# A mixture-of-experts layer: routing in steps of 2, 2 and 4 token groups, a fourth PSUM bank, and output units evicted by ScalarE

## The chip, the core and the metric

The kernel runs on one core of one Trainium2 chip, as one launch. The metric is the device time of a launch in microseconds; the lower, the better. Engine names in the profile: PE is TensorE's matrix multiply and PEld its weight load, DVE is VectorE, ACT is ScalarE, POOL is GpSimd, SP is SyncE, which here only issues DMAs (SPq).

## What is computed

The reference is a chain of two layers over 16 x 256 = 4096 tokens of 256 values. The first (a recurrence of 256 steps, then an expert layer) isn't touched. The second begins with a mixture of one shared and eight routed experts, and that is where the change lies:

```
shared_out = (silu(x @ sw1.T) * (x @ sw3.T)) @ sw2.T        # hidden 512
s          = sigmoid(x @ router_w.T + t_bias)               # 8 scores a token
topk       = the two largest of s + router_bias
gates      = s[topk] / sum(s[topk])
routed_out = sum over topk of gate * (gelu(x @ rw1[e].T) @ rw2[e].T)   # hidden 128
out        = (shared_out + routed_out) / 3
```

A quantised feed-forward layer of hidden width 1024 follows; its scales need the maximum over all of `out`, so nothing of it starts before the last token of the mixture.

## The kernel before, in words

**Tokens and units.** The 4096 tokens are 32 tiles of 128, or 8 groups of 4 tiles (512 tokens). Every product is split into three half-precision products of high and low parts (`split_matmul`, matmuls on L709 of the profile). Work of the shared expert is cut into 96 *units* (`UNIT`, `first_layer`, `output_unit`): for each group eight first-layer units (`w` = 0 to 7, alternately a piece of `sw1` and of `sw3`; 6 matmuls of 512 columns each) and four output units (one tile of 128 tokens each, 12 matmuls of 256 columns). The output units of a group come two units later than its last first-layer unit. For an even first-layer unit ScalarE makes a tanh (L866) and VectorE multiplies (L1051); for an odd one VectorE multiplies (L1058); then ScalarE makes the high part (`hi_part`, L857) and VectorE the low part (`lo_part`, L1034) for the output units. An output unit's result is scaled into `y` by VectorE (L1047), for the last group by ScalarE (L875). Units share three PSUM banks (`BANKS`, `unit_bank`): unit v waits until unit v - 3 has been read.

**Input.** A group's input must be split and transposed before anything uses it: ScalarE makes the high part (`input_hi`, L839), VectorE the low part (`input_lo`, L1029, two instructions a group), TensorE transposes each into PSUM bank 0 or 1 (`transposes`, L722), ScalarE copies each out (`input_T`, L850).

**Routing.** It goes in `STEPS_M` = 4 steps of two groups. In a step TensorE computes the scores (`router`), and VectorE goes through `MIX_OPS` = 32 small operations (`mix_route_op`, L951 to L1012), one waiting for the other; ScalarE makes the sigmoid between operations 0 and 1 (L892). Operation 14 gives `m16_m`, the marks of chosen experts; from them TensorE counts ranks (`mix_ranks`, L739 and L741), which operation 28 needs. Operation 31 gives the row numbers `mslot_of`. The running offsets `base` pass from step to step. Units are placed between: `STEP_AT` = (0, 6, 15, 27, 41) gives each step its units. In steps 1 to 3 VectorE evicts one unit after operation 0, one after 8, one after 14, and the step's other units after operation 31; only then does it make the low parts of the next groups. So the instruction order of every engine is fixed by hand; an engine that waits holds up all that is behind it.

**Scatter.** For each group, `mixture_pool` has POOL scatter 4 tiles x 2 choices = 8 times 128 rows to `mrows` in memory (L1398). It needs the step's operation 31.

**Tiles.** The routed experts work on 39 slot tiles (`SLOT_TILES`; 32 of 256 rows, 7 of 128). After step 2 (groups 0 to 5), `early_table_op` works out expert and place of the first 16 tiles (`EARLY`) from `base`; the rest follow in `late_tables`. SP then waits for the scatters of groups 0 to 5 and loads rows (L1866) and weights (L1873) tile by tile, up to four ahead (`ROW_BUFS`); at tile 2 (`PADS_AT`) it issues 8 loads of padding rows (L1851). Only tile 16 and later wait for groups 6 and 7. For tile n TensorE transposes tile n + 1 (L799), does the first product of n, then the units of `tile_units(n)`, then the second product of n - 1. Two units a tile go up to n = 6, one after that, none in the last; 10 units (`TAIL_UNIT`) follow the tiles. Results are scattered by POOL (L1406), loaded back by SP (L1897) and added to `y` by VectorE (L1160, L1161).

The bank rule and the unit placement before:

```
def unit_bank(v):
    return 8 - BANKS + v % BANKS
upto = lambda n: min(STEP_AT[STEPS_M] + min(2 * n, n + 7), TAIL_UNIT)
```

## Time and profile before

| what | us |
|---|---|
| median of three runs | 1167.83 (1167.16 to 1171.23) |
| the profiled execution, its own time | 1169.48 |
| its span in the profile | 1167.7 |
| TensorE busy / weight loads | 984.9 / 769.3 |
| VectorE busy | 820.3 |
| ScalarE busy | 539.1 |
| POOL busy | 368.6 |

The span is what the profile sees between first and last instruction; the 1.8 us to the execution's own time lie around it. The times of all instructions below are counted from the start of the span. The mixture stage runs from about 767 us (last expert tile of the first layer) to 1051 us (last combination). In a timeline row, what stands in square brackets is the idle time of that engine just before the instruction, and what ended it. Matmuls are pipelined; a group of them with "x24" is one row with its first start and its whole extent.

### The profile page before, as it was taken

The numbers are of one execution on the slowest core, as the hardware profiler recorded it, in microseconds if no ns is written. First come the engines' busy times: TensorE is split into PE (matmuls) and PEld (weight loads), VectorE is DVE, ScalarE is ACT, GpSimd is POOL, SyncE is SP. The second block draws the span as 40 slices with busy tenths as digits, with TensorE's granted clock in tenths as the row PEclk, the third lists the DMA queues.
The fourth block names the chain that finished last, engine by engine and source line by source line (L and its number), as shares of the span: only waits on it lengthen the run. The fifth ranks groups of instructions, "written<-read, shape, count | busy, mean of one in ns | idle before, by whom it ended". The sixth has DMA issues, their size and how long they took to land.

```text
span 1167.7 us, 30237 instructions
## 1 busy us (share of the span) xinstructions
PE 984.9 (84%) x9856; PEld 769.3 (66%) x9868; DVE 820.3 (70%) x2889; ACT 539.1 (46%) x1742; POOL 368.6 (32%) x414
## 2 busy tenths in 40 slices
PE   6777777877776999999999999965779999917897
PEld 5565665656564888888888888743446778613355
DVE  5676776767776769896556556537566877798887
ACT  4555555555555333333333333453324666504376
POOL 1001121121122657534333333216645466502000
PEclk9999999999999999999999999978789999968999
DMA  8223232333232559645444334374246688670024
GB/s 244 91 64 101 78 114 75 100 89 99 84 99 77 128 99 194 120 88 72 60 67 65 58 63 57 60 218 159 84 122 202 199 267 257 197 255 0 1 37 108
DMA packets 124997, 132.94 MB, mean 114 GB/s; under 512 B 57890, under 2 KB 104099, under 8 KB 124675
## 3 DMA queue, kind: packets, MB, share of 16 engines
q1 hardware_dynamic: 103746, 91.49, 29.1%
q0 software_dynamic: 21120, 39.77, 14.8%
q8 instruction: 74, 1.21, 0.4%
q14 instruction: 57, 0.46, 0.1%
HBM read 73.50 MB, written 56.87 MB: 112 GB/s over the span
## 4 chain that ended last, share of the span: by engine, by line
PE 67%; DVE 16%; ACT 9%; issue 4%; DMA 3%; SPq 0%; DVEq 0%; POOLq 0%
PE ps L1469 16%; PE ps L1479 15%; PE ps L709 14%; PE ps L2109 8%; DVE ps L2036 6%; PE ps L2114 5%; ACT work L1960 4%; ACT ps L1955 4%; DVE imax L1319 2%; DVE W L1160 2%; PE ps L2079 2%; PE ps L1228 2%; PE ps L1233 1%; PE ps L1199 1%; PE ps L799 1%
## 5 line engine op out<-in xcount | busy, mean ns | idle before, releaser
L1498 ACT ACTIVATE lane<-ps,b_now 128x256 f32<-128x256 f32 (+1 forms) x312 | 141.5, 454 | 244.8 <-PE ps L1469 230.6
L1469 PE MATMUL ps<-lane,W 128*128 128x256 f16 (+1 forms) x1872 | 203.4, 265 | 1.7 <-issue 1.1
L1479 PE MATMUL ps<-W,lane 128*128 x1704 | 192.8, 273 | 0.8 <-DVE lane L1577 0.6
L1469 PEld LDWEIGHTS ps<-lane,W 128*128 x1872 | 173.4, 98 | 27.6 <-issue 4.7
L1479 PEld LDWEIGHTS ps<-W,lane 128*128 128x128 f16 x1704 | 165.5, 98 | 22.3 <-issue 1.9
L1659 POOL DMA_INDIRECT results<-lane,dest x71 | 113.8, 1603 | 201.0 <-DVE lane L1563 151.0
L2109 PE MATMUL ps<-work 128*128 128x16 f16 x2048 | 98.9, 177 | 86.8 <-ACT work L1960 86.2
L2109 PEld LDWEIGHTS ps<-work 128*128 128x128 f16 x2048 | 76.2, 107 | 138.7 <-ACT work L1960 137.3
L1577 DVE TENSOR_TENSOR lane<-lane 128x256 f16<-128x256 f32 (+1 forms) x312 | 125.7, 403 | 10.8
L1629 POOL DMA_INDIRECT rows<-work,slot_of x64 | 63.3, 989 | 156.4 <-DVE ps L2036 152.5
L1575 DVE CAST lane<-lane 128x256 f16<-128x256 f32 (+1 forms) x312 | 92.1, 295 | 21.2 <-ACT lane L1498 21.0
L2052 DVE TENSOR_TENSOR work<-ps,work 128x32 f16<-128x32 f32 x256 | 48.9, 191 | 78.3 <-ACT ps L1962 78.1
L2079 PE MATMUL ps<-work 128*128 128x128 f32 x256 | 98.3, 490 | 5.5 <-DVE work L2000 4.9
L2036 DVE TENSOR_TENSOR_SCAN ps<-ps,work 128x64 f32<-128x64 f32 x256 | 76.3, 298 | 30.8 <-ACT ps L1955 8.0
L709 PE MATMUL ps<-W,work 128*128 128x512 f16 x384 | 97.3, 404 | 0.0
L2019 DVE SCALAR_TENSOR_TENSOR work<-ps,alpha,work 128x16 f32<-128x16 f32 x510 | 93.2, 224 | 0.0
L1955 ACT ACTIVATE ps<-ps 128x32 f32<-128x32 f32 x256 | 46.6, 182 | 93.9 <-PE ps L2114 93.9
L1563 DVE SCALAR_TENSOR_TENSOR lane<-ps,b_now 128x512 f32<-128x512 f32 (+1 forms) x39 | 25.1, 643 | 92.3 <-PE ps L1479 92.3
L1960 ACT ACTIVATE work<-ps 128x32 f16<-128x32 f32 x256 | 50.5, 197 | 75.2 <-DVE ps L2036 69.8
L1406 POOL DMA_INDIRECT mresults<-lane,mdest x71 | 69.1, 973 | 50.5 <-DVE lane L1138 36.2
L1950 ACT ACTIVATE W<-stage 128x128 f16<-128x128 f32 x256 | 78.7, 308 | 1.2 <-DMA stage<-in_w2T 1.2
L2060 DVE SCALAR_TENSOR_TENSOR W<-stage,W 128x128 f16<-128x128 f32 x256 | 71.5, 279 | 1.1 <-ACT W L1950 1.1
(273 smaller groups left out, 1636.1 us busy)
## 6 DMA issues: line engine op xcount, KB each, us to landing
stage<-rweights SPq DMA_DIRECT2D x39, 256.0 KB
W<-mrows SPq DMA_DIRECT2D x32, 260.0 KB, 3.6
stage<-in_w1T SPq DMA_DIRECT2D x16, 512.0 KB, 3.7
stage<-in_w2T SPq DMA_DIRECT2D x16, 512.0 KB, 4.0
b_now<-in_b SPq DMA_DIRECT2D x39, 128.0 KB, 3.0
work<-in_zT SPq DMA_DIRECT2D x32, 128.0 KB, 2.2
results<-in_xn SPq DMA_DIRECT2D x32, 128.0 KB
W<-results SPq DMA_DIRECT2D x16, 256.0 KB, 3.9
```

Of the source, the lines that this page charges most:

```text
L709: last = pe.matmul(dst, lhs(a, k), rhs(b, k), start=(n == 0 and k == ks[0]), stop=(n == 2 and k == ks[-1]))
L1469: last = pe.matmul(ps[:, f % 4, 0:wide], of_e(W1[:, bass.ds(e, 1), a, k, f * P:(f + 1) * P]), xrows[:, b, k], start=(i == 0 and k == 0), s ...
L1479: last = pe.matmul(ps[:, 4 + q, 0:D], hid[:, a, f, q * P:(q + 1) * P], of_e(W2[:, bass.ds(e, 1), b, f]), start=(i == 0 and f == 0), stop=( ...
L1498: act.activation(v4[:, f % 4, 0:wide], ps[:, f % 4, 0:wide], ACT.Relu, bias=b1_now[:, p, f:f + 1], scale=A_SCALE / W_SCALE).then_inc(l1_v, 1)
L1577: dve.tensor_tensor(lo, v, hi, ALU.subtract).then_inc(l1_hid, 1)
L1659: pool.indirect_dma_start(out=results_d, in_=obuf[:, p, q], in_offset=None, compute_op=ALU.add, out_offset=bass.IndirectOffsetOnAxis(ap=de ...
L1955: act.activation(gate[:, :, :, 1], ps[:, 2 * (j % 2):2 * (j % 2) + 2, c:c + BATCH], ACT.Tanh, scale=0.5 / PRE_SCALE).then_inc(gate_ready, 1)
L1960: act.activation(hring[:, j % 2, 0, :, c:c + BATCH], u[:, :, :, 1], ACT.Tanh, scale=0.5)\
L2019: dve.scalar_tensor_tensor(zs[:, j % 2, c // BATCH, k, :, 1], h[:, k], alpha[:, k:k + 1], z[:, j, k, c:c + BATCH], ALU.mult, ALU.add).then ...
L2036: dve.tensor_tensor_scan(ps[:, 5, 0:2 * DB], ps[:, 6, 0:2 * DB], zs[:, j % 2, s % STEPS_PER_TILE].rearrange("p c b v -> p (c b v)"), 0.0, ...
L2079: pe.matmul(dst, wz[:, k, cols], z[:, slot, k, :], start=(k == 0), stop=False, skip_group_check=True)
L2109: pe.matmul(ps[:, b + m, c:c + BATCH], w[:, k, m * P:(m + 1) * P], hring[:, prev, 0, k, pc:pc + BATCH], start=False, stop=False, skip_grou ...
```

## The change

- Routing has three steps of 2, 2 and 4 groups (`STEP_GROUPS`). All small tiles of a step grow to 16 token tiles; in the last step the ranks are counted over two halves of 8 tiles and one slot each for the sum (`STEP_SLOTS` = 18), and the sum after groups 4 and 5 is kept in `base_early`, on which the first table of 16 tiles is built, as before on `base`. The operations are otherwise the same 32.
- The orders of TensorE, ScalarE and VectorE are written anew: step 0 with units 0 to 3, step 1 with 4 to 7, the input of groups 4 to 7 with 8 and 9, step 2 with 10 to 12, then the offsets' copy, the early table, and units 13 to 29. The tiles begin at unit 30 (`TILES_FROM`) instead of 41; 56 instead of 45 units are spread over them, two a tile up to tile 9, then one or two.
- Up to unit 29 the units use four banks (4 to 7), then three (5 to 7); the second product of tile 1, which uses bank 4, waits for its last unit.
- ScalarE evicts the output units of all groups.
- Scratch of the routing moves into the last group's part of `y`.

The diff, cut to its core (the scores' and operations' slices in `mix_route_op` only take the step's width; semaphores are renumbered for two-group scatters):

```diff
 TAIL = 4
 MROW = D + TAIL
-PAIR = 2 * GT
-STEPS_M = GROUPS // 2
+STEP_GROUPS = (range(0, 2), range(2, 4), range(4, 8))
+STEPS_M = len(STEP_GROUPS)
+HALF_STEP = 2 * GT
+STEP_TILES = max(len(g) for g in STEP_GROUPS) * GT
+STEP_SLOTS = STEP_TILES // HALF_STEP * (HALF_STEP + 1)
 TILE_BUFS = 3
 ROW_BUFS = 4
 GATE_BUFS = 6
 MIX_OPS = 32
 UNITS = 2 * HSC + GT
-STEP_AT = (0, 6, 15, 27, 41)
+TILES_FROM = 30
...
 
-    upto = lambda n: min(STEP_AT[STEPS_M] + min(2 * n, n + 7), TAIL_UNIT)
+    upto = lambda n: TILES_FROM + min(2 * n, 8 + (TAIL_UNIT - TILES_FROM - 8) * n // SLOT_TILES)
     return range(upto(n), upto(n + 1))
...
-        BANKS = 3
-
         def unit_bank(v):
-            return 8 - BANKS + v % BANKS
+
+            return 4 + v % 4 if v < TILES_FROM else 5 + v % 3
+
+        LAST_IN_4 = max(v for v in range(TILES_FROM) if unit_bank(v) == 4)
+
+        def same_bank(v):
+
+            return max((u for u in range(max(v - 4, 0), v) if unit_bank(u) == unit_bank(v)), default=None)
 
         def is_last(g):
             return isinstance(g, int) and g == GROUPS - 1
...
+        def step_of(g):
+            return next(m for m in range(STEPS_M) if g in STEP_GROUPS[m])
+
+        def read_of(u):
+
+            g, w = UNIT[u]
+            return (first_read, 2 * HSC * g + w + 1) if w < 2 * HSC else (out_read, GT * g + w - 2 * HSC + 1)
...
-                flat = m16_m[:].rearrange("p j e -> p (j e)")
+                slots = slots_of(m)
                 pe.wait_ge(router_step, MIX_OPS * m + 15)
-                pe.matmul(MIX_RANKS, tri[:], flat, start=True, stop=False, skip_group_check=True)
-                for j in range(PAIR):
-                    last = pe.matmul(MIX_RANKS[:, (j + 1) * E:], ones16[:],
-                                     m16_m[:, j:j + 1].broadcast_to([P, PAIR - j, E]),
-                                     start=False, stop=(j == PAIR - 1), skip_group_check=True)
+                pe.matmul(MIX_RANKS[:, 0:slots * E], tri[:], m16_m[:, 0:slots].rearrange("p j e -> p (j e)"), start=True,
+                          stop=False, skip_group_check=True)
+                for j in range(slots - 1):
+                    if j % (HALF_STEP + 1) != HALF_STEP:
+                        last = pe.matmul(MIX_RANKS[:, (j + 1) * E:slots * E], ones16[:],
+                                         m16_m[:, j:j + 1].broadcast_to([P, slots - 1 - j, E]),
+                                         start=False, stop=(j == slots - 2), skip_group_check=True)
                 last.then_inc(rank_ps, 1)
 
             def shared(v):
                 g, w = UNIT[v]
-                if v >= BANKS:
-                    g0, w0 = UNIT[v - BANKS]
-                    if w0 < 2 * HSC:
-                        pe.wait_ge(first_read, 2 * HSC * g0 + w0 + 1)
-                    else:
-                        pe.wait_ge(out_read, GT * g0 + w0 - 2 * HSC + 1)
+                if same_bank(v) is not None:
+                    pe.wait_ge(*read_of(same_bank(v)))
...
-            for m in range(STEPS_M):
-                for g in (2 * m, 2 * m + 1):
-                    router(g)
-                for v in steps_units(m, 0, 3):
+            def units(a, b):
+                for v in range(a, b):
                     shared(v)
-                mix_ranks(m)
-                if m < STEPS_M - 1:
-                    transposes(2 * m + 2)
-                for v in steps_units(m, 3, 5):
-                    shared(v)
-                if m < STEPS_M - 1:
-                    transposes(2 * m + 3)
-                for v in steps_units(m, 5):
-                    shared(v)
+
+            for g in (0, 1):
+                router(g)
+            units(0, 3)
+            mix_ranks(0)
+            units(3, 4)
+            for g in (2, 3):
+                transposes(g)
+            units(4, 5)
+            for g in (2, 3):
+                router(g)
+            units(5, 7)
+            mix_ranks(1)
+            units(7, 8)
+            for g in (4, 5):
+                transposes(g)
+            units(8, 9)
+            for g in (6, 7):
+                transposes(g)
+            units(9, 10)
+            for g in (4, 5, 6, 7):
+                router(g)
+            units(10, 13)
+            mix_ranks(2)
+            units(13, TILES_FROM)
...
                 if n >= 2:
                     pe.wait_ge(mout_set, n - 1)
+                elif n == 1:
+                    pe.wait_ge(*read_of(LAST_IN_4))
...
-                elif is_last(g) and w >= 2 * HSC:
-                    if w == 2 * HSC:
+                elif w >= 2 * HSC:
+                    if is_last(g) and w == 2 * HSC:
                         hi_part(HSC * GROUPS - 1)
-                        act.wait_ge(out_read, GT * g)
                     act.wait_ge(unit, v + 1)
                     act.activation(y[:, GT * g + w - 2 * HSC], ps[:, unit_bank(v), 0:D], ACT.Copy, scale=1.0 / OUT_SCALE)\
...
+            def units(a, b):
+                for v in range(a, b):
+                    shared(v)
+
+            def sigmoid(m):
+                t = tiles_of(m)
+                act.wait_ge(router_step, MIX_OPS * m + 1)
+                act.activation(score_[:, 0:t], r_sel_[:, 0:t], ACT.Tanh, scale=0.5).then_inc(rt_sig, 1)
+
+            for g in (0, 1):
                 input_hi(g)
-            for g in range(2):
+            for g in (0, 1):
                 input_T(g)
-            for m in range(STEPS_M):
-                act.wait_ge(router_step, MIX_OPS * m + 1)
-                act.activation(score, r_sel, ACT.Tanh, scale=0.5).then_inc(rt_sig, 1)
-                if m == 0:
-                    for g in (2, 3):
-                        input_hi(g)
-                for v in steps_units(m, 0, 3):
-                    shared(v)
-                for g in (2 * m + 2, 2 * m + 3):
-                    if m and g < GROUPS:
-                        input_hi(g)
-                if m < STEPS_M - 1:
-                    input_T(2 * m + 2)
-                for v in steps_units(m, 3, 5):
-                    shared(v)
-                if m < STEPS_M - 1:
-                    input_T(2 * m + 3)
-                for v in steps_units(m, 5):
-                    shared(v)
+            sigmoid(0)
+            for g in (2, 3):
+                input_hi(g)
+            units(0, 2)
+            for g in (2, 3):
+                input_T(g)
+            units(2, 4)
+            sigmoid(1)
+            for g in (4, 5):
+                input_hi(g)
+            units(4, 6)
+            for g in (6, 7):
+                input_hi(g)
+            for g in (4, 5):
+                input_T(g)
+            units(6, 8)
+            for g in (6, 7):
+                input_T(g)
+            units(8, 10)
+            sigmoid(2)
+            units(10, TILES_FROM)
...
-                ins = dve.tensor_reduce(slot_m[:], t8_m, AX.X, ALU.add)
+                if m == STEPS_M - 1:
+                    link(dve, dve.tensor_tensor(base_early[:], ranks[:, HALF_STEP], base[:], ALU.add))
+                link(dve, dve.tensor_tensor(base[:], ranks[:, slots_of(m) - 1], base[:], ALU.add))
+                ins = dve.tensor_reduce(slot_m[:, :, 0:T], t8, AX.X, ALU.add)
...
-                    if is_last(g):
-                        if q == 0:
-                            lo_part(HSC * GROUPS - 1)
-                        return
-                    dve.wait_ge(unit, v + 1)
-                    dve.tensor_scalar(y[:, GT * g + q], ps[:, unit_bank(v), 0:D], 1.0 / OUT_SCALE, None, ALU.mult)\
-                       .then_inc(out_read, 1)
+                    if is_last(g) and q == 0:
+                        lo_part(HSC * GROUPS - 1)
                 elif w % 2 == 0:
                     dve.wait_ge(th_ready, h + 1)
                     dve.scalar_tensor_tensor(vs[:, h % 3], v32[:, h % 2], 1.0, ps[:, unit_bank(v)], ALU.add, ALU.mult)\
...
-            for g in range(2):
+            def units(a, b):
+                for v in range(a, b):
+                    shared(v)
+
+            def ops_and_units(m, a, b, c, d):
+                ops(m, 0, 1)
+                units(a, b)
+                ops(m, 1, 9)
+                units(b, c)
+                ops(m, 9, 15)
+                units(c, d)
+                ops(m, 15, MIX_OPS)
+
+            for g in (0, 1):
                 input_lo(g)
-            for m in range(STEPS_M):
-                u = steps_units(m)
-                if m == 0:
-                    ops(m, 0, MIX_OPS)
-                    input_lo(2)
-                    for v in u[0:2]:
-                        shared(v)
-                    input_lo(3)
-                    for v in u[2:]:
-                        shared(v)
-                else:
-                    ops(m, 0, 1)
-                    shared(u[0])
-                    ops(m, 1, 9)
-                    shared(u[1])
-                    ops(m, 9, 15)
-                    shared(u[2])
-                    ops(m, 15, MIX_OPS)
-                    if m < STEPS_M - 1:
-                        input_lo(2 * m + 2)
-                    else:
-                        dve.wait_ge(router_step, MIX_OPS * STEPS_M)
-                        dve.tensor_copy(mends[:], base[:]).then_inc(ends_ready, 1)
-                    for v in u[3:5]:
-                        shared(v)
-                    if m < STEPS_M - 1:
-                        input_lo(2 * m + 3)
-                    for v in u[5:]:
-                        shared(v)
-                if m == STEPS_M - 2:
-                    dve.wait_ge(router_step, MIX_OPS * (STEPS_M - 1))
-                    for n in range(EARLY_OPS):
-                        early_table_op(dve, n, mix_tables)
-                    dve.tensor_scalar(mine[:, 0:EARLY], tile_f[:, 0, 0:EARLY], -1.0, float(E), ALU.mult, ALU.add)\
-                       .then_inc(mine_set, 1)
+            ops(0, 0, MIX_OPS)
+            for g in (2, 3):
+                input_lo(g)
+            units(0, 2)
+            ops_and_units(1, 2, 3, 4, 5)
+            for g in (4, 5, 6, 7):
+                input_lo(g)
+            units(5, 10)
+            ops_and_units(2, 10, 11, 12, 13)
+            dve.wait_ge(router_step, MIX_OPS * STEPS_M)
+            dve.tensor_copy(mends[:], base[:]).then_inc(ends_ready, 1)
+            for n in range(EARLY_OPS):
+                early_table_op(dve, n, mix_tables, base_early)
+            dve.tensor_scalar(mine[:, 0:EARLY], tile_f[:, 0, 0:EARLY], -1.0, float(E), ALU.mult, ALU.add).then_inc(mine_set, 1)
+            units(13, TILES_FROM)
...
         def mixture_pool(pool):
             rows_flat = mrows_d.rearrange("r s n -> (r s) n")
             for g in range(GROUPS):
-                m = g // 2
-                pool.wait_ge(router_step, MIX_OPS * (m + 1))
+                pool.wait_ge(router_step, MIX_OPS * (step_of(g) + 1))
                 pool.wait_ge(xn_lo, 2 * g + 2)
...
-            pool.memset(m16_m[:, PAIR], 0.0).then_inc(m16_zero, 1)
+            pool.memset(m16_m[:], 0.0).then_inc(m16_zero, 1)
```

## Rows read from the trace of the kernel before

**Rows 1.** Windows: us, busy us (instructions) of each engine, clock, DMA share, GB/s.

```profile
784.50:888.90 104.40, 75.80 (x601) 44.09 (x599) 67.81 (x210) 34.13 (x55) 57.82 (x58) 0.84 0.43 143
888.90:1023.00 134.10, 129.25 (x1134) 96.98 (x1132) 99.51 (x296) 84.16 (x155) 74.90 (x77) 1.00 0.74 223
```

**Rows 2.** Waits of TensorE, 768 to 892 us: total us, times, longest us.

```profile
PE ps L739 <- DVE m_m L971: 11.0, 3, 4.9
PE ps L722 <- DVE work L1029: 10.8, 3, 5.4
```

**Rows 3.** Timeline, step 1: start us, busy us, line, shapes [idle before, releaser].

```profile
802.74 0.22 DVE L951 SCALAR_TENSOR_TENSOR W<-ps,t_bias 128x64 f32<-128x64 f32 x1 [0.84 <-PE ps L709]
...
809.97 0.21 PE L739 MATMUL ps<-m_m,tri 128*128 128x72 bf16 x1 [3.37 <-DVE m_m L971]
...
815.27 0.17 DVE L1012 CAST mslot_of<-slot_m 128x16 uint32<-128x16 f32 x1
815.36 1.28 DVE L1029 SCALAR_TENSOR_TENSOR work<-W,work 128x512 f16<-128x512 f32 x2
```

**Rows 4.** Timeline of POOL, the row scatters; then line L1398 by source.

```profile
793.50 1.19 POOL L1398 DMA_INDIRECT mrows<-W,mslot_of  x1 [21.90 <-DVE mslot_of L1012]
...
842.37 1.04 POOL L1398 DMA_INDIRECT mrows<-work,mslot_of  x1 [6.40 <-DVE mslot_of L1012]
...
876.33 0.97 POOL L1398 DMA_INDIRECT mrows<-work,mslot_of  x1 [13.35 <-DVE mslot_of L1012]
...
895.43 1.00 POOL L1398 DMA_INDIRECT mrows<-work,mslot_of  x1 [0.30 <-issue]
...
L1398 POOL DMA_INDIRECT mrows<-W,mslot_of x32: 965/969/1495, 793.5 to 835.0; - x32
...
DMA to landing us min/median/max: 2.4/2.5/3.7
```

**Rows 5.** Timeline of SP's DMA issues at the start of the tiles.

```profile
868.19 2.72 SPq L1866 DMA_DIRECT2D W<-mrows  x3
...
877.00 10.60 SPq L1851 DMA_DIRECT2D mrows<-in_pads  x8
...
891.73 0.39 SPq L1866 DMA_DIRECT2D W<-mrows  x1
```

**Rows 6.** Timeline of TensorE around the first tiles.

```profile
871.65 7.37 PE L709 MATMUL ps<-W,work 128*128 128x512 f16 x24
...
888.95 0.61 PE L799 MATMUL ps<-identh,W 128*128 128x128 f16 x8
...
903.72 0.61 PE L799 MATMUL ps<-identh,W 128*128 128x128 f16 x8
```

**Rows 7.** Lines by form, 770 to 1052 us: busy, mean ns | idle before.

```profile
L850 ACT ACTIVATE W<-ps 128x1024 f16<-128x1024 f16 x16 | 15.9, 1018 | 19.4 <-PE ps L722 19.4
...
L1047 DVE TENSOR_SCALAR W<-ps 128x256 f32<-128x256 f32 x28 | 11.8, 420 | 13.4 <-PE ps L709 13.4
...
L875 ACT ACTIVATE W<-ps 128x256 f32<-128x256 f32 x4 | 1.5, 384 | 5.2 <-PE ps L709 5.2
...
L1005 DVE TENSOR_TENSOR W<-W 128x128 f32<-128x128 f32 x4 | 1.2, 292 | 0.1
```

**Rows 8.** Page, DMA issues: count, KB each, median us to landing.

```profile
W<-mrows SPq DMA_DIRECT2D x32, 260.0 KB, 3.6
```

**Rows 9.** Chain that ended last: start us, us, what; two kinds of tile.

```profile
904.33 3.93 PE ps L709 x36
908.70 3.92 PE ps L709 x30
...
955.39 2.60 PE ps L709 x18
958.44 2.61 PE ps L709 x18
```

**Rows 10.** Timeline of TensorE, the last tile's second product.

```profile
1012.35 0.50 PE L709 MATMUL ps<-stage,lane 128*128 128x256 f16 x3 [0.71 <-DVE lane L1129]
```

110 lines of the change are left out of this document (59 added, 51 removed).

## The prediction

> **What bounds the kernel now.** I split the mixture stage by windows first. From 784.5 us (first shared unit) to 888.9 us (first tile's transposes) TensorE is busy 75.8 of 104.4 us at a mean granted clock of 0.84, and from 888.9 to 1023 us it is busy 129.25 of 134.1 us at 1.00 [rows 1]. So the first stretch has 28.6 us idle and, as the clock has the levels 1.2 and 2.4 GHz, about a third of it at the lower one, idle included; the second has nearly nothing to give. The waits name the idle: TensorE waits 11.0 us for m16 (the ranks, three steps) and 10.8 us for the input's low parts, which VectorE makes only after its 32 routing operations [rows 2]. The timeline of step 1 shows the shape: operation 0 at 802.74, ranks at 809.97 after 3.37 us idle, last operation at 815.27, then the low parts at 0.64 us each [rows 3].
>
> Behind routing hangs a second chain. POOL scatters 8 rows of 128 tokens per group, 64 in all, 1.27 us apart (876.33 to 895.43 is 15 steps); it starts at 793.50 and sits idle 6.40 and 13.35 us before the third and fourth steps, since routing is late. A scatter lands 2.5 us after its issue [rows 4]. SP loads the first tile's rows at 868.19, after the tables and the scatters of groups 0 to 5 [rows 5]. TensorE comes to them only at 888.95 [rows 6], since it works off 41 units first: the rows lie ready for some 17 us.
>
> **The change, part by part.** It moves routing ahead in the orders of TensorE, ScalarE and VectorE, and TensorE enters the tile stage after 30 units instead of 41.
>
> Step 0 keeps its operations; the scatters start at 793.5 as now. Step 1: group 3 is transposed right behind group 2, and only five units lie before the routers (now six). By hand, from the spacings of [rows 3] and the 1.02 us copy of a transposed half [rows 7], operation 0 comes at about 800.4 instead of 802.74 and the last at 812.0 instead of 815.27. POOL's first 16 scatters end at 814.6 (16 x 1.27 after 793.5, and 0.8 us of slower ones), so POOL goes straight on to 835.2; what step 1 gains is lost in front of POOL.
>
> Step 2 holds four groups. VectorE makes eight low parts (8 x 0.64 = 5.1 us, to 817.1). TensorE and ScalarE then alternate through banks 0 and 1: eight halves, whose 1.02 us copies mostly can't be hidden, with units 8 and 9 between, one of them at the low clock. I get the last copy at 823.6, the four routers' end at 826.3, operation 0 at 826.5. Operations 1 to 14 are 128 elements wide; the trace has only a 128x128 product, 292 ns [rows 7], so with 0.03 us between, 14 x 0.32 = 4.5 us and ranks at 831.7 (bounds: as quick as the 64-wide operation of 0.22 us [rows 3], 1 us less; twice that, 2 us more; I take the value of the row with the same width). From ranks to the last operation it is 5.3 us now [rows 3], of which a first layer's eviction and low part take 1.3; in step 2 an output unit lies there. The doubled widths and the second copy of the offsets give back 0.9: last operation at 836.6. Before, step 2 released POOL at 842.37 and step 3 at 876.33 [rows 4]; now groups 4 to 7 are all free at about 837.
>
> The fourth bank and ScalarE's evictions let TensorE work meanwhile: units 10 to 13 are output units and need only ScalarE (384 ns each, 420 on VectorE [rows 7]), so units 14 to 17 find free banks while VectorE is in its last 17 operations and the eleven of the tables. By hand TensorE still idles 2.1 us (group 2's low part), 3.5 (ranks 1), 4.0 (group 4's low part), 2 (copies), 1.5 (ranks 2), 1.5 (unit 18's bank) and 0.9 us (unit 22's input); unit 29 ends near 857.5. The 28 evictions add 28 x 0.384 = 10.8 us to ScalarE and take 11.8 us off VectorE. In the tile stage these are busy 84 and 99.5 of 134 us [rows 1]; TensorE covers both there, so I cost this at nothing; were ScalarE the bound of the stage, it would cost up to the 10.8 us. The 17-matmul rank update instead of 9 (0.5 us) lies ahead of operations that VectorE has to do anyway.
>
> **The first tile.** POOL starts group 4 at 837.1; 16 x 1.273 = 20.4, end 857.5; the last, issued at 856.5, lands at 859.0. SP wakes and loads a register, for which I take 0.9 us (three loads of rows are issued in 2.72 us, each with its register [rows 5]): rows 0 at 859.9 instead of 868.19. They take 3.6 us to land [rows 8]: TensorE's first tile transposes start at 863.5 instead of 888.95. TensorE idles from 857.5 to 863.5: the late thing is now the scatter chain.
>
> **The sum.** The tile stage starts 25.4 us earlier, but with 11 more units in it. A tile with two units takes 4.37 us (904.33 to 908.70), with one 3.05 (955.39 to 958.44) [rows 9]: 1.32 us a unit, 14.5 us. Gain 10.9. Against it:
> - The low clock after the 6 us gap. After the longest wait, 4.9 us [rows 2], 24 matmuls of 512 took 7.37 us [rows 6] where four units at 1.32 give 5.3: 2.1 us. Part of it falls into waits for the first copies; I take 1.5.
> - The pads. SP issues 8 pad loads, 10.6 us, between rows 3 and rows 4 [rows 5]. Now they hide: rows 4, at 891.73, is needed at 903.72 [rows 6]. At 877.00 they followed straight on step 3's release of 876.33 [rows 4]; without that wait they come about 7 us after rows 0, from 867 to 877.5. Rows 4 land at 881, their weights at 882; TensorE wants both at 879.8 (863.5, the 14.8 us from 888.95 to 903.72, and 1.5). Cost 2.0 (bounds 0, and 5 if rows 4 queues behind 2 MB of pads).
> - In favour: the last tile has two units beside it, which cover a 0.71 us wait [rows 10].
>
> 10.9 - 1.5 - 2.0 + 0.7 = 8.1 us. The profiled execution spans 1167.7 us and lasts 1169.48; the median of the three runs is 1167.83, and the gain is taken off that: 1159.7, about 1160. What follows the tiles (last units, combination, last layer) is untouched.
>
> **A rule against it.** The change packs VectorE's work beside an unbroken scatter chain. The rows: scatters of 965 to 1495 ns, median 969 [rows 4], while VectorE routed; few were slow, so I keep 1.27 us a step. The Trainium skill, "SBUF — State Buffer", section "Who interferes with whom", says that GpSimd is locked out while VectorE runs a two-port mode or, where GpSimd reads, an instruction with two SBUF inputs, and that GpSimd's own DMAs then starve for descriptors. By the rule the price would be rival 3's.
>
> **Rivals.**
> 1. *The tile start slips and most of the gain is given back.* All that puts the last routing operation past 836.6, or rows 4 past its need, goes one to one into the end. For it: eight half transposes are a ping-pong of two engines at a clock that falls in such gaps, and the wide operations are estimated. 4 to 8 us late gives 1164 to 1168.
> 2. *POOL runs at its floor.* If routing is quicker, POOL never idles after 793.5: 48 scatters end at 855.6, rows 0 at 858, and the gain is 10.9 + 1.9 + 0.7 = 13.5 less 0 to 3: 1154 to 1157. For it: step 1 is ready 3 us before POOL; against: step 2 is not.
> 3. *Slower: the scatters stretch.* The tile start now hangs on 48 scatters in a row. If each took the longest duration seen, 1.495 instead of 0.969 us, the last of 48 would be issued at 793.5 + 47 x 1.8 = 878.1 and rows 0 at 881.5, 21.6 us after my forecast: 1181. It decides from rows 0 at about 868: later, nothing is gained; from 874 on it is slower by over 0.5%. Against it: the medians are tight.
> 4. *Work only changes places.* It goes from a stage with idle TensorE into a full one, and the idle is traded for 6 us before the first tile, a low clock and pads: 0 to 3 us, 1165 to 1168.
>
> **Numbers.** Forecast 0.53 (its own range 1157 to 1163), rivals 1 and 4 together 0.25, rival 2 0.12, rival 3 and other delays of that size 0.10. About 0.5%, 5.8 us, is what a measurement of this kernel tells from no change. The forecast lies past it but for its upper edge: faster 0.63, same 0.27, slower 0.10. The range 1152 to 1168 leaves out rival 3 and little else.
>
> **What would show it.** Right: last routing operation near 837, the first 32 scatters without a gap, rows 0 near 860, first tile transposes near 863 after some 6 us idle, two units per tile at 4.37 us through tile 9, a wait of 1 to 3 us for rows 4 or their weights, the combination starting near 1015 instead of 1023. Wrong: a TensorE no longer full in the tile stage (VectorE or ScalarE bound at two units a tile), scatters over 1.3 us apart, or a first tile past 868.

## The result, and the profile after

The changed kernel takes 1165.08 us (median of 7 runs, 1163.92 to 1168.16) where the kernel before, run beside it, takes 1170.28 (7 runs, 1167.16 to 1171.76): ratio 0.9962, 95% interval 0.9948 to 0.9976. That is 4.4 us (2.8 to 6.1) less, where 8.1 were forecast: about half. The direction held, and so did the wide range of 1152 to 1168; the forecast's own range of 1157 to 1163 did not (and the gain taken off the 1167.83 that it started from gives 1163.4, just above it). The profiled execution spans 1163.0 us (1167.7 before).

Two windows of the changed kernel, up to the first tile's transposes and from there to the combination (columns as in [rows 1], the row of sums left out):

```profile
784.20:862.80 78.60, 56.93 (x510) 35.15 (x506) 53.03 (x157) 33.48 (x56) 53.75 (x53) 0.89 0.40 139
862.80:1017.40 154.60, 147.07 (x1223) 107.96 (x1223) 100.70 (x288) 95.37 (x181) 80.35 (x83) 0.97 0.73 220
```

Against [rows 1], TensorE is idle 21.7 us instead of 28.6 in the first and 7.5 instead of 4.9 in the second, and the second is no longer at the full clock (0.97 instead of 1.00). Something new stands inside the tile stage. First VectorE's routing, which went faster than forecast (operation 0 and last operation of steps 1 and 2, and between them the low parts; it answers to [rows 3]):

```profile
799.78 0.23 DVE L1004 SCALAR_TENSOR_TENSOR W<-ps,t_bias 128x64 f32<-128x64 f32 x1 [3.13 <-PE ps L732]
...
810.55 0.17 DVE L1067 CAST mslot_of<-W 128x16 uint32<-128x16 f32 x1
810.63 4.90 DVE L1084 SCALAR_TENSOR_TENSOR work<-W,work 128x512 f16<-128x512 f32 x8
...
824.50 0.29 DVE L1004 SCALAR_TENSOR_TENSOR W<-ps,t_bias 128x128 f32<-128x128 f32 x1
...
835.05 0.18 DVE L1067 CAST mslot_of<-W 128x32 uint32<-128x32 f32 x1
```

POOL's first scatter, the 33rd (group 4) and the 48th, in the timeline (answers to [rows 4]):

```profile
793.21 1.19 POOL L1440 DMA_INDIRECT mrows<-W,mslot_of  x1 [22.01 <-DVE mslot_of L1067]
...
835.92 0.97 POOL L1440 DMA_INDIRECT mrows<-work,mslot_of  x1 [0.30 <-issue]
...
855.63 0.96 POOL L1440 DMA_INDIRECT mrows<-work,mslot_of  x1 [0.30 <-issue]
```

All idle before scatters after the first is the 0.3 us between two issues: POOL runs at its floor from 793 us on, and the last routing operation, at 835.05, is 0.9 us ahead of it. SP's DMA issues at the start of the tiles (answers to [rows 5]; "rows 4" is the load of tile 4's rows, and so on):

```profile
859.62 2.83 SPq L1908 DMA_DIRECT2D W<-mrows  x3
...
867.20 9.95 SPq L1893 DMA_DIRECT2D mrows<-in_pads  x8
877.98 0.39 SPq L1908 DMA_DIRECT2D W<-mrows  x1
```

And TensorE from the first tile's transposes to the sixth's, every L835 row (answers to [rows 6]):

```profile
862.82 1.04 PE L835 MATMUL ps<-identh,W 128*128 128x128 f16 x8 [6.52 <-DMA W<-mrows]
865.82 1.04 PE L835 MATMUL ps<-identh,W 128*128 128x128 f16 x8 [1.96 <-DMA W<-mrows]
...
871.13 0.61 PE L835 MATMUL ps<-identh,W 128*128 128x128 f16 x8
...
875.48 0.61 PE L835 MATMUL ps<-identh,W 128*128 128x128 f16 x8
...
883.02 1.04 PE L835 MATMUL ps<-identh,W 128*128 128x128 f16 x8 [3.01 <-DMA W<-mrows]
...
888.94 0.61 PE L835 MATMUL ps<-identh,W 128*128 128x128 f16 x8
```

The reader is to see two holes. At tile 0 TensorE waits 6.5 us for rows; that was forecast. At tile 4 it waits again, 3.0 us, and its transposes then take 1.04 us instead of 0.61, as after the first hole. Windows of TensorE alone (us, busy us, granted clock, DMA share, GB/s) show the clock:

```profile
863.00:866.60 3.60, 1.64 (x16) 0.50 0.91 283
...
871.10:879.90 8.80, 8.80 (x77) 1.00 0.88 293
883.00:886.00 3.00, 2.98 (x19) 0.50 0.99 331
...
889.00:893.00 4.00, 4.00 (x31) 1.00 0.53 131
```

The granted clock is at 0.50, the lower of its two levels (1.2 GHz), behind either hole, and at 1.00 in between. The chain that ended last says whose work it is (start, us, what):

```profile
876.63 0.53 SPq L1893
...
877.98 5.00 DMA W<-mrows
882.98 0.05 issue
883.02 1.04 PE ps L835 x8
```

The chain leaves TensorE here and runs through SP's pad loads (L1893) and the transfer behind them. The combination then starts at 1017.44 us instead of 1023.18 (first line after, second before):

```profile
1017.44 2.53 DVE L1203 TENSOR_TENSOR W<-W,stage 128x1024 f32<-128x1024 f32 x2
```
```profile
1023.18 2.53 DVE L1160 TENSOR_TENSOR W<-W,stage 128x1024 f32<-128x1024 f32 x2
```

**The account.** The first tile's transposes start 26.1 us earlier (862.82 against 888.95 in [rows 6]). Eleven more units take 14.5. From tile 0's to tile 5's transposes it is 26.1 us; before it was 19.1 (14.8 to tile 4 in [rows 6], and 4.37 more by [rows 9]): 7.0 lost. The rest of the stage is 1.1 us shorter, the last tile's covered wait among it. 26.1 - 14.5 - 7.0 + 1.1 = 5.7 us, which is the combination's 5.74. Of the 7.0, tile 3 to 4 takes 7.54 and tile 4 to 5 5.92 instead of 4.37 each: 4.7 us for the pads, and 2.3 for the first tiles.

The two profiles above agree in their first scatter within 0.3 us (793.50 and 793.21), so their clock times could be compared directly. In the profiles of this study the first scatter comes anywhere from 793.2 to 797.3 us. Stages of different kernels are therefore compared below by the time from first scatter to the start of the combination, called **D**. It is 229.7 us before and 224.2 after. D comes from one profiled execution of each kernel, while the ratios come from all timed ones; where the two differ, the text gives both.

### The profile page after: what moved, and what is told of

The parts are those of the page before. It is cut to its first block, busy times and chain, and to the rows that moved or that the text cites. A ratio compares the mean times of both kernels' runs of the same rounds, so it can differ in the third digit from the quotient of the medians.

```text
span 1163.0 us, 30198 instructions
## 1 busy us (share of the span) xinstructions
PE 985.7 (85%) x9855; PEld 772.0 (66%) x9867; DVE 807.8 (69%) x2829; ACT 549.5 (47%) x1769; POOL 370.8 (32%) x414
## 3 DMA queue, kind: packets, MB, share of 16 engines
q0 software_dynamic: 21120, 39.77, 14.8%
q8 instruction: 74, 1.21, 0.4%
## 4 chain that ended last, share of the span: by engine, by line
PE 62%; DVE 16%; ACT 9%; issue 5%; DMA 4%; POOL 2%; SPq 2%; DVEq 0%; POOLq 0%
PE ps L1511 15%; PE ps L1521 14%; PE ps L732 11%; PE ps L2151 8%; DVE ps L2078 6%; PE ps L2156 5%; ACT work L2002 4%; ACT ps L1997 4%; POOL mrows L1440 2%; DVE imax L1362 2%; DVE W L1203 2%; PE ps L2121 2%; PE ps L1271 2%; PE ps L1276 2%; PE ps L1242 1%
## 5 line engine op out<-in xcount | busy, mean ns | idle before, releaser
L1540 ACT ACTIVATE lane<-ps,b_now 128x256 f32<-128x256 f32 (+1 forms) x312 | 141.5, 454 | 244.7 <-PE ps L1511 229.7
L1619 DVE TENSOR_TENSOR lane<-lane 128x256 f16<-128x256 f32 (+1 forms) x312 | 125.7, 403 | 10.8
L732 PE MATMUL ps<-W,work 128*128 128x512 f16 x384 | 92.5, 391 | 2.0 <-DVE W L1101 2.0
```

The lines of the kernel that those rows point to most:

```text
L732: last = pe.matmul(dst, lhs(a, k), rhs(b, k), start=(n == 0 and k == ks[0]), stop=(n == 2 and k == ks[-1]))
L1540: act.activation(v4[:, f % 4, 0:wide], ps[:, f % 4, 0:wide], ACT.Relu, bias=b1_now[:, p, f:f + 1], scale=A_SCALE / W_SCALE).then_inc(l1_v, 1)
L1619: dve.tensor_tensor(lo, v, hi, ALU.subtract).then_inc(l1_hid, 1)
```

## The experiments

All ran in five timed rounds beside the kernel before, the first four on one occasion, the next four on another, the last four on a third, each time on another chip; so kernels of different groups are compared by their ratios to the kernel before. Unless said otherwise each is the changed kernel with one edit.

**1. Pads early.** Is the second hole the pads' place in SP's queue?

```diff
             load_weights_of(0)
+            pad_rows_out()
             for i in range(GROUPS // 2 - 1):
                 sp.wait_ge(moved[i], 4 * GT * 16)
...
-                if n == PADS_AT:
-                    pad_rows_out()
```

> The changed kernel, with the eight pad loads issued right after the first tile's weights, in the 20 us in which SP waits for the scatters of groups 0 to 5, instead of between rows 3 and rows 4. Theory (the pads are what was mis-sized): rows 4 are issued some 10 us earlier, TensorE's 3.0 us wait for them goes, and with it the low clock after it (another 1.5 us): 4 to 4.5 us faster than the changed kernel, ratio to the kernel before 0.992 to 0.993. Rival (rows 4 are late because POOL's scatters of groups 6 and 7 still run and share the DMA engines): the wait stays at 2 us or more and the time within 1 us of the changed kernel, ratio 0.995 to 0.997. Second rival (two megabytes of pads now compete with the scatters of groups 4 and 5): the first rows come later than 859.6 and part of the gain is lost at the 6.5 us wait.

Measured: 1161.27 us (1160.66 to 1163.99), ratio 0.9925 (0.9909 to 0.9942), D 219.2. SP issues the pads at 841 us, while it would wait for scatters. TensorE's transposes in the timeline, tiles 0 to 4:

```profile
864.77 1.04 PE L835 MATMUL ps<-identh,W 128*128 128x128 f16 x8 [6.56 <-DMA W<-mrows]
867.16 1.03 PE L835 MATMUL ps<-identh,W 128*128 128x128 f16 x8 [1.35 <-DMA W<-mrows]
...
872.94 0.61 PE L835 MATMUL ps<-identh,W 128*128 128x128 f16 x8
877.28 0.61 PE L835 MATMUL ps<-identh,W 128*128 128x128 f16 x8
881.66 0.61 PE L835 MATMUL ps<-identh,W 128*128 128x128 f16 x8
```

The first hole stands as it was, the second is gone, and D falls by 5.0 us, where the account has 4.7 for the pads. By the ratios it is 4.3 us.

**2. Tiles from unit 35.** What is the first hole worth?

```diff
-TILES_FROM = 30
+TILES_FROM = 35
```

> The changed kernel with TILES_FROM = 35: five more units (6.6 us) ahead of the tiles, 51 instead of 56 beside them. Theory (the first rows, not TensorE, set the start of the tiles, since POOL's 48 scatters in a row end at their floor): rows 0 are issued at 859.6 as before, the 6.5 us wait before the first tile is filled with units, the clock is not lowered there (another 1 to 2 us); the tiles come with five units less. If the pads' wait is as before, 6 to 8 us faster than the changed kernel, ratio to before 0.989 to 0.991. But a faster start also brings TensorE sooner to rows 4: its wait may grow by up to 1.5 us. Rival (work only changes places, and the tile stage is bound by something other than TensorE): less than 2 us.

Measured: 1161.53 us (1158.25 to 1162.67), ratio 0.9914 (0.9896 to 0.9932), D 217.9. Five units fill the first hole (no wait before tile 0, 1.63 us before tile 1), but the second grows, as TensorE comes to tile 4 sooner and its rows don't:

```profile
887.15 1.04 PE L835 MATMUL ps<-identh,W 128*128 128x128 f16 x8 [4.63 <-DMA W<-mrows]
```

So the two holes are coupled: part of what is won at the first is lost at the second. What is left is 6.4 us of D, 5.6 by the ratios.

**3. VectorE evicts the output units.** ScalarE's evictions undone, but for the last group.

```diff
-                elif w >= 2 * HSC:
-                    if is_last(g) and w == 2 * HSC:
+                elif is_last(g) and w >= 2 * HSC:
+                    if w == 2 * HSC:
...
+                    dve.wait_ge(unit, v + 1)
+                    dve.tensor_scalar(y[:, GT * g + q], ps[:, unit_bank(v), 0:D], 1.0 / OUT_SCALE, None, ALU.mult)\
+                       .then_inc(out_read, 1)
```

> The changed kernel with output units evicted by VectorE again (the last group by ScalarE). My prediction costs ScalarE's evictions at nothing in the tile stage, where TensorE covers both, and sees their use in the routing: without them units 10 to 13 wait for VectorE's operations, so TensorE idles about 4 to 6 us more before unit 29. That eats the 6.5 us wait before the first tile and no more, unless the low clock comes in: within 1.5 us of the changed kernel, 0.995 to 0.998 to before. Rival (the evictions are needed in the tile stage with two units per tile): 4 us or more slower than the changed kernel, and a TensorE that is not full between tiles 5 and 10.

Measured: 1165.18 us (1162.77 to 1167.2), ratio 0.9953 (0.9935 to 0.9971): the changed kernel's time. Ranks wait 2.52 instead of 1.33 us in step 2 and TensorE waits 7.33 instead of 6.52 before tile 0, D is 226.1; the ratios don't show these 1.9 us, and the profiled execution was the slowest of the six. Rows 0 and the first tile's transposes:

```profile
862.79 2.85 SPq L1914 DMA_DIRECT2D W<-mrows  x3
```
```profile
866.44 1.03 PE L835 MATMUL ps<-identh,W 128*128 128x128 f16 x8 [7.33 <-DMA W<-mrows]
```

Rows 0 go 67.5 us behind the first scatter instead of 66.4. POOL doesn't idle; its 48 scatters themselves take 50.2 us instead of 49.0 in all, as ten instead of six are longer than 1.1 us. Which engine evicts was worth nothing that the timed runs tell.

**4. Three banks.** `unit_bank(v)` is `5 + v % 3` throughout, and the wait of tile 1 is gone.

> The changed kernel with units in three banks throughout. Theory: the fourth bank saves one unit's time of idle at each place where VectorE is away (4 us in all), which lies ahead of the 6.5 us wait for the first rows: no change in the time, within 1 us of the changed kernel (ratio to before 0.995 to 0.997), with the wait before the first tile shrunk to 1 to 4 us. It can delay the routers too: if unit 5, 6 or 9 is held up, the last routing operation comes later, but POOL has about 1 us of room. Rival: the fourth bank carries the gain, 3 us or more slower.

Measured: 1171.9 us (1169.29 to 1175.68, 12 runs), ratio 1.0012 (0.9999 to 1.0025), D 230.5. Here my theory fell: I had expected little, and all of the gain went. TensorE's wait ahead of unit 3 in step 0, and POOL's idle before groups 2 and 4, from the timelines:

```profile
798.64 2.74 PE L731 MATMUL ps<-W,work 128*128 128x512 f16 x6 [6.10 <-DVE W L1098]
```
```profile
818.75 1.16 POOL L1437 DMA_INDIRECT mrows<-W,mslot_of  x1 [2.07 <-DVE mslot_of L1064]
...
845.00 0.97 POOL L1437 DMA_INDIRECT mrows<-work,mslot_of  x1 [4.62 <-DVE mslot_of L1064]
```

Unit 3 now needs unit 0's bank, which VectorE reads (L1098) after 32 operations and four low parts; and unit 3 stands on TensorE ahead of the transposes for step 1. Routing of steps 1 and 2 comes late, POOL runs dry twice, 6.7 us, and rows 0 go at 868.63.

**5. Three banks, unit 3 behind the transposes.**

```diff
             mix_ranks(0)
-            units(3, 4)
             for g in (2, 3):
                 transposes(g)
-            units(4, 5)
+            units(3, 5)
```

> Three banks for all units, as in the last call (1171.9 us, 6 to 7 slower than with four), but unit 3 stands behind the transposes of groups 2 and 3 on TensorE instead of ahead of them. Theory C (the fourth bank is worth what it is only since unit 3 stands in front of step 1's input: its bank is read by VectorE after 32 operations and four low parts): step 1's input no longer waits 6.1 us behind unit 3, its last operation comes at about 811 to 813 instead of some 816, POOL has no idle before group 4 or under 2 us, rows 0 go at about 861 to 864, and the time is 1165.5 to 1168 us. Theory D (the fourth bank is needed all along, at units 4 to 17 as well): step 1 is better by 3 us, but waits for banks return at units 5 to 8 and 14 to 17 (1 to 3 us each), POOL still idles 4 us before group 4, and the time stays at 1169 to 1172 us.

Measured: 1168.19 us (1167.17 to 1171.18, 12 runs), ratio 0.9987 (0.9976 to 0.9998), D 227.0: between what the two theories gave, and both are partly right. 3.5 of the 6.2 us of D come back with the place of unit 3. The other 2.8 stay: TensorE still waits 0.91 and 1.65 us for banks in step 1 and 1.46 in front of step 2, and POOL idles once:

```profile
840.70 0.96 POOL L1436 DMA_INDIRECT mrows<-work,mslot_of  x1 [3.44 <-DVE mslot_of L1063]
```

**6. The fourth bank alone in the kernel before.** Its units 0 to 40 go round banks 4 to 7.

> The kernel before with the fourth bank alone: units 0 to 40 go round four banks, the second product of tile 1 waits for the last unit in the fourth; orders, steps and evictions as before. Theory C (the bank pays only in the new order): the waits in the kernel before are for m16 (11.0 us) and for low parts (10.8 us), neither a bank; time within 2 us of the kernel before, ratio 0.998 to 1.001. Theory D (banks held by VectorE while it routes cost in every order): waits for evictions behind operation 31 shrink, routing of steps 1 to 3 comes 1 to 3 us sooner each, and 3 to 5 us are gained, ratio 0.996 or less.

Measured: 1169.71 us (1168.86 to 1173.02, 12 runs), ratio 0.9995 (0.9983 to 1.0008), D 230.2. Waits for m16 (11.0 us) and low parts (10.8) are those of [rows 2] to the tenth. The bank is worth nothing by itself and about 6 us in the new order: it is a condition of the order, not a gain of its own.

**7. Pads after tile 8.** `PADS_AT = 8` instead of 2.

> The changed kernel with the padding rows loaded after tile 8 instead of after tile 2, nothing else. Theory A (the pads cost only because four tiles of lead aren't there yet so shortly after the start): rows 4 are issued about 867 us, 10 us sooner, TensorE has no wait of 3 us at tile 4; SP's 10 us of pads then fall into a time in which rows are four tiles (17 us) ahead, so they hide but for 0 to 2 us: 1160.5 to 1162.5 us, as with the pads ahead of the scatters (1161.3). Theory B (2 MB of pads and 11 us of SP cost the tile stage the same wherever they stand in it): a wait of 2 to 4 us for rows or weights about tile 10 or 11 (near 910 us) takes the place of the one at tile 4, and the time is that of the changed kernel, about 1165.

Measured: 1168.22 us (1165.81 to 1170.92, 12 runs), ratio 0.9984 (0.9972 to 0.9995), D 225.0. The wait moved with the pads. SP's queue (first fence) and TensorE's transposes of tile 10 (second):

```profile
895.35 10.52 SPq L1893 DMA_DIRECT2D mrows<-in_pads  x8
906.68 0.40 SPq L1908 DMA_DIRECT2D W<-mrows  x1
```
```profile
910.57 0.62 PE L835 MATMUL ps<-identh,W 128*128 128x128 f16 x8 [3.43 <-DMA W<-mrows]
```

I had taken four tiles of lead to be 17 us. Tile 10's rows would have gone at 895.4 without the pads and are wanted at 907.1, so the lead in the steady stage is 11.7 us; 10.5 us of pads and 3.9 us of landing don't fit into it. The pads cost at both places between tiles that were tried. D is 0.8 us longer than with pads at tile 2, and the rows show it: tile 10's transposes come 3.6 us late and the tile behind them takes 6.36 instead of 4.37 us, 5.6 us against 4.7. The ratios differ by 2.6 us, with intervals that touch; what may be real of the rest is not explained.

**8. Pads early and tiles from unit 35**, edits 1 and 2 together.

> Both edits of the last call at once: the padding rows are loaded right behind the first weights, ahead of the waits for the scatters, and the tiles start at unit 35 instead of 30. Each alone gave about 4 us. Theory A (two separate holes: 6.5 us of idle TensorE ahead of the first tile, of which five units of 1.32 us fill 6.6, and 3.0 us for the rows of tile 4 with the low clock behind it, 4.5 in all): both are closed, and the gains add up to 8 to 10 us against the changed kernel, 1155 to 1157 us, a ratio to the kernel before of 0.986 to 0.989; the trace has no wait of TensorE for rows over 1 us up to tile 6, and the combination starts about 9 us ahead of 1017.4. Theory B (both edits remove the same low-clock period, or TensorE then meets another limit, as VectorE's evictions at two units a tile): 1159 to 1161 us, ratio about 0.992, with a new wait for a DVE or ACT instruction in the first tiles.

Measured: 1153.89 us (1150.16 to 1154.92, 4 runs), ratio 0.9861 (0.9845 to 0.9878), D 210.0. TensorE's transposes of tiles 0, 1, 2 and 4:

```profile
862.11 0.62 PE L835 MATMUL ps<-identh,W 128*128 128x128 f16 x8
864.42 0.62 PE L835 MATMUL ps<-identh,W 128*128 128x128 f16 x8 [1.69 <-DMA W<-mrows]
868.15 0.61 PE L835 MATMUL ps<-identh,W 128*128 128x128 f16 x8
...
876.86 0.61 PE L835 MATMUL ps<-identh,W 128*128 128x128 f16 x8
```

The wait at tile 4 is gone, and D is 14.2 us less than in the changed kernel, more than the 5.0 and 6.4 of the edits alone: as if the coupling of experiment 2 were released. The account comes to nearly the same: the five units give 6.6, the pads 4.7, and the first tiles' 2.3 us of low clock and waits go as well, 13.6 in all. By the ratios it is 11.8 us, against 4.3 and 5.6 alone; that the two give more together than one by one lies inside the intervals and rests on D, whose profiled execution was here the fastest of the four. The forecast of 8 to 10 us was short.

**9. The gap kept warm.** 28 useless matmuls of 512 columns ahead of the first tile's transposes.

> The changed kernel with 28 matmuls of 512 columns into PSUM bank 0, of no use to the result, ahead of the first tile's transposes: 28 x 0.22 = 6.2 us, in the 6.5 us in which TensorE waits for rows 0. Theory A (the low granted clock after the gap costs what the forecast gave it, 1.5 us): the first tile's transposes start where they did (863 us) but at the full clock, rows 1 are still waited for (a gap of about 2 us), and the third tile's transposes come about 1 us sooner than 8.3 us after the first; time 0.5 to 1.5 us less than the changed kernel, 1163.5 to 1164.6. Theory B (the low clock hides in the waits for rows 1 and the first copies): no difference, 1165 us. If the matmuls run at the low clock (12 us), the first tile is 4 to 6 us late and the time is 1169 to 1171.

Measured: 1164.25 us (1163.47 to 1166.3, 6 runs), ratio 0.995 (0.9933 to 0.9968); the changed kernel beside it 0.9963 (experiment 12). TensorE's transposes of tiles 0, 1, 2 and 4:

```profile
864.25 0.62 PE L835 MATMUL ps<-identh,W 128*128 128x128 f16 x8 [1.87 <-DMA W<-mrows]
866.43 0.62 PE L835 MATMUL ps<-identh,W 128*128 128x128 f16 x8 [1.56 <-DMA W<-mrows]
870.13 0.61 PE L835 MATMUL ps<-identh,W 128*128 128x128 f16 x8
...
883.60 1.04 PE L835 MATMUL ps<-identh,W 128*128 128x128 f16 x8 [4.58 <-DMA W<-mrows]
```

The clock stays up (0.62 us), and tile 2 comes 5.9 us after tile 0 instead of 8.3. But the wait at tile 4 grows from 3.01 to 4.58 us and D is 224.2, as without the matmuls. In the changed kernel the first low clock costs nothing: TensorE only reaches sooner the rows that the pads hold up. The time lies in theory A's range of 1163.5 to 1164.6, but D speaks against it, and the ratio's 1.5 us less lie inside the intervals.

**10. Routing in four steps of two groups**, placement, banks and evictions as changed. TensorE's part of it (ScalarE's and VectorE's follow it, and the early table is built on `base` after step 2, the offsets' copy after step 3):

```diff
-STEP_GROUPS = (range(0, 2), range(2, 4), range(4, 8))
+STEP_GROUPS = (range(0, 2), range(2, 4), range(4, 6), range(6, 8))
...
-            units(8, 9)
-            for g in (6, 7):
-                transposes(g)
-            units(9, 10)
-            for g in (4, 5, 6, 7):
+            units(8, 10)
+            for g in (4, 5):
                 router(g)
             units(10, 13)
             mix_ranks(2)
-            units(13, TILES_FROM)
+            for g in (6, 7):
+                transposes(g)
+            units(13, 14)
+            for g in (6, 7):
+                router(g)
+            units(14, 17)
+            mix_ranks(3)
+            units(17, TILES_FROM)
```

> The changed kernel with its last routing step of four groups undone: groups 4 and 5, then 6 and 7, as steps 2 and 3, with units 10 to 12 and 14 to 16 between their operations; the low parts and transposes of groups 6 and 7 follow step 2's operations. Placement, banks and evictions as changed. Theory A (POOL is at its floor from 793 us on, so any routing that stays ahead of it is as good): step 2's last operation comes some 6 to 8 us sooner (about 828), step 3's about 845, both before POOL asks for them (835 and 856); rows 0 as before at about 859.6, TensorE's gap ahead of the first tile 1 to 4 us longer or shorter without any effect; time within 1.5 us of the changed kernel, 1163.5 to 1166.5. Theory B (the grouping carries the gain: 32 more small operations put VectorE's evictions behind): TensorE comes to the first tile after 866 us, or the pads, which wait for step 3, slip; time 1167 to 1171.

Measured: 1165.73 us (1163.04 to 1168.03, 9 runs), ratio 0.9956 (0.9942 to 0.997), D 224.3: the changed kernel to the tenth. Step 2's last operation comes at 830.00 instead of 835.05; TensorE reaches the first tile at 865.31 with rows 0 already there, and waits 4.42 us for rows 4. The step of four groups, the largest piece of new code, is worth nothing. By elimination with experiments 3 and 6 the gain belongs to what is left, routing's place ahead of the units together with tiles from unit 30. These two were not taken apart: no run starts the tiles sooner in the old order, where rows 0 went at 868.19 us and lay ready for some 17 us.

**11. Pads early and tiles from unit 37** (and the search for a unit's predecessor in its bank over eight units instead of four).

> The better kernel of the last call (padding rows early, tiles from unit 35; 1153.9 us) with the tiles from unit 37. Its TensorE still waits 1.7 us for rows 1 and comes to the first tile at 862.1, rows 0 having landed about 1 us earlier at the latest. Theory A (each unit ahead of the tiles is worth 1.32 us until rows 0 and 1 are in): the first tile starts at about 864.7, the wait for rows 1 is gone, and 0.5 to 1.7 us are gained: 1152.2 to 1153.4 us. Theory B (the waits before are for VectorE's evictions, so two more units only lengthen it): the same time or 1 us more, 1154 to 1155.

Measured: 1151.05 us (1150.83 to 1153.65, 5 runs), ratio 0.9839 (0.982 to 0.9858), D 209.5. This beats both kernels: 18.9 us (16.6 to 21.1) under the one before. From the first tile on TensorE is full again, at the full clock, as in the second row of [rows 1]:

```profile
784.20:865.60 81.40, 65.92 (x587) 40.71 (x588) 57.63 (x166) 36.67 (x63) 55.18 (x54) 0.91 0.50 167
865.60:1003.70 138.10, 134.32 (x1165) 99.97 (x1163) 95.83 (x280) 91.88 (x175) 79.64 (x81) 1.00 0.76 228
```

Two units more than experiment 8 gave 0.5 us of D: TensorE now comes to the first tile at 865.6, and the wait before tile 1 is ScalarE's copy (1.21 us), not rows. The time is under the 1152.2 to 1153.4 of theory A, but that the step from 35 to 37 is a gain by itself the ratios don't show; their intervals overlap.

**12. The changed kernel again**, unaltered.

> The changed kernel once more, unaltered, on the same chip as the three beside it: a median near 1165.1 us, ratio to the kernel before 0.995 to 0.998. The question it answers is how far a second profile of the same program repeats the first: start of the first scatter (793.2), first tile's transposes (862.8), start of the combination (1017.4) and the 145.6 us from there to the end, against 144.5 in the kernel before. If the 1.0 us between those belongs to the change, it stays at 145.6 within 0.2; if it is the phase of the run, it comes out anywhere from 144.0 to 145.6, as it did in the other experiments.

Measured: 1165.71 us (1164.8 to 1167.17, 8 runs), ratio 0.9963 (0.9949 to 0.9977). Its first scatter is at 794.61, the first tile at 864.76, the combination at 1019.02, D 224.4; from the combination to the end it takes 144.0 us. In the first profile this was 145.6, in the kernel before 144.5. In the first profile the combination starts 5.7 us earlier than before and the span is only 4.7 us shorter; the 1.0 us that seemed given back behind the mixture isn't the change's.

## Why the prediction came out as it did

- **The bound** was read rightly: the idle before the tiles was routing's, and the rows lay ready while TensorE worked off units.
- **Routing's schedule** was right within 2 us, each time a little too late: operation 0 of step 1 at 799.78 (forecast 800.4), of step 2 at 824.50 (826.5), ranks at 829.73 (831.7), last operation at 835.05 (836.6). The 128-wide operation took 0.29 us, as its row said. What it came out early, POOL's floor swallowed: it asked at 835.92.
- **The first tile** was right: rows 0 at 859.62 (859.9), transposes at 862.82 (863.5), 6.52 us idle (6).
- **Rival 2's mechanism was true and its time wrong.** POOL did run at its floor, but forecast and floor lay close together here: the 48th scatter was issued at 855.63, forecast 856.5. Rival 2 had the 48th end at 855.6 and rows 0 go at 858; they came at 856.6 and 859.62, and behind them stood the same pads.
- **The step that failed is the pads term of the sum: 2.0 us forecast, 4.7 measured.** The queue order and the issue were seen (forecast 877.5, measured 877.98); that rows 4 would land 3.6 us later, the page's median, was the choice that failed. They took 5.0. The upper bound of 5 us was given for rows 4 that come right behind 2 MB of pads, and so they stood. But tile 10's rows landed in 3.9 us behind the same pads (experiment 7), so how much of the 5.0 is the queue behind the pads stays open. And a wait of 3.0 us has a price behind it that I gave only to the first hole: the next tile ran at the low clock, 5.92 us instead of 4.37. Experiment 1 takes the whole term away, and experiment 7 moves it to tile 10.
- **The low clock after the first gap**, 1.5 us forecast, was 2.3 us in length, but experiment 9 shows that it was no term beside the pads: with it gone, rows 4 were waited for longer. I had added up costs that lie in one chain. Read as a chain, the forecast had tile 4's transposes at 881.8 us (863.5 + 14.8 + 1.5 + 2.0); they came at 883.0, although the first tile was 0.7 us early. These 1.2 us and the 1.55 of low clock behind them, less 0.4 for the rest of the stage, are the 2.4 us between 8.1 and 5.7.
- **The account by these terms:** 8.1, + 0.7 for the earlier start, - 0.8, - 2.7, + 0.4 for the rest of the stage: 5.7 us at the combination. The ratio shows 4.4 (2.8 to 6.1); the difference is inside the interval. By the prediction's own mark of 5.8 us a gain of 4.4 counts as no change, to which it had given 0.27, and not as the faster kernel of 0.63.
- **The fourth bank** I tied to units 14 to 17. Its use is mainly at unit 3, ahead of step 1's input, and then at the units between (experiments 4 and 5): 5.8 us by the ratios, which I had in the schedule only because I had let unit 3 run. The step of the forecast stood, its reason was incomplete. **ScalarE's evictions**, costed at nothing, were worth nothing that the timed runs tell (experiment 3; 1.9 us in one profile).
- **Rival 3** is out: scatters took 969 ns in the median and up to 1502, as before, although VectorE was busy 53 of 78.6 us beside them. On the rule of the Trainium skill, "SBUF — State Buffer", section "Who interferes with whom": had it held POOL up here as rival 3 priced it, the 48th scatter would have been issued at 878; it was at 855.6. VectorE had work of one kind that it names beside them: the eight low parts from 810.63 to 815.53 us read two tiles of SBUF each. Of the four scatters beside them two took 0.97 and 0.99 us and two 1.50. The same section of the Trainium skill reports that a `tensor_copy` stalled such DMAs and a `tensor_tensor` did not. So some scatters may have been held up by half a microsecond; what held them no run tells apart. Over all profiles the 48 scatters take 48.1 to 50.2 us, where 48 medians of 0.969 make 46.5: up to 3.7 us of delay, not the 25 that 48 scatters of 1.495 would have. **Rival 1** named in its second half what happened, rows 4 past their need, going one to one into the end, and its times, 1164 to 1168, hold the 1165.08; together with rival 4 it had been given 0.25. **Rival 4** named low clock and pads as well, and its 0 to 3 us of gain fall just short of 4.4.

## What to carry to other kernels

When a stage is made to start earlier, everything in its DMA queue that used to hide has to be timed anew from the new start: here a one-off of 10 us, harmless before, took half of the gain, and moving its issue ahead of the loop, into a wait that the queue had anyway, with five to seven units more ahead of the tiles, made 4 us of gain into 16 to 19. Measure how far ahead loads really run (11.7 us here) instead of counting buffers. A wait of a few microseconds of TensorE is to be priced with the slow stretch behind it, and waits that lead into one another are not to be added; which buffer an early instruction needs, and who reads it when, decides whether a new order works at all.

## What the runs showed of the hardware that was not expected

- One load of 260 KB took 5.0 us to land right behind eight pad loads (median 3.5 in this profile); in the middle of the stage, behind the same pads, it took 3.9. In the eight profiles with the pads at tile 2 of the new order, tile 4's transposes began 3.8 to 5.0 us after the issue of its rows.
- Behind a wait of TensorE of only 3.0 us (tile 4) the granted clock was 0.50 for some 3 us, as behind the one of 6.5 us; the tile behind it took 5.92 instead of 4.37 us. In the other seven profiles waits of 2.4 to 4.6 us stood there, and the tile behind them took 5.8 to 6.7 us at a mean granted clock of 0.65 to 0.74.
- The same program repeated the stretch from first scatter to combination within 0.2 us (D 224.2 and 224.4), while the time of its first scatter moved by 1.4 us and of the stretch behind the combination by 1.6: differences of single profiles under 2 us are to be read stage by stage.
